# Window attention block: first norm moved into the feed-forward, input bias on ScalarE, row maxima through four 32-row matmul tiles, new orders

**Profile.** How to read it: one execution, slowest core, us unless ns; L and a number is a source line. 1 busy time by engine, 2 the same in 40 slices (tenths; PEclk the granted TensorE clock), 3 DMA queues, 4 the chain that set the end, 5 groups by cost and what they waited for, 6 DMA issues and landing times.

```text
span 1494.2 us, 45914 instructions; the slowest of 8 cores (1481.4 to 1494.2 us)
## 1 busy us (share of the span) xinstructions
PE 1116.9 (75%) x20718; PEld 542.6 (36%) x20796; DVE 1034.3 (69%) x1451; ACT 718.1 (48%) x1138; POOL 273.4 (18%) x151
## 2 busy tenths in 40 slices
PE   1466978696868788786888796878787878764973
PEld 0234343434333333334343434343434334412321
DVE  3234778777877676777778676878777777776843
ACT  0232636363636455454455453646363645444655
POOL 0212121313122222222212021131312122010000
PEclk9977989899999989899889798989898888966997
DMA  2000000000000000001010100000000000076996
GB/s 78 1 3 12 23 3 30 28 30 31 31 31 30 31 29 30 31 3 59 3 59 2 59 2 31 31 31 30 31 30 31 30 31 2 32 167 146 250 266 162
DMA packets 46646, 72.54 MB, mean 49 GB/s; under 512 B 7788, under 2 KB 42228, under 8 KB 42484
## 3 DMA queue, kind: packets, MB, share of 16 engines
q1 hardware_dynamic: 42764, 52.67, 13.1%
q10 hardware_dynamic: 3688, 16.93, 2.9%
HBM read 34.84 MB, written 33.62 MB: 46 GB/s over the span
## 4 chain that ended last, share of the span: by engine, by line
PE 50%; DVE 18%; issue 10%; POOL 7%; SPq 6%; ACT 4%; DMA 2%; ACTq 1%; another core or an unknown queue 1%; DVEq 0%; POOLq 0%
PE ps L668 8%; PE ps L681 7%; POOL rstd L392 7%; PE ps L579 6%; PE ps L602 5%; PE ps L571 5%; PE ps L516 4%; PE ps L478 4%; SPq L353 4%; DVE z L1199 3%; PE ps L542 3%; PE ps L616 2%; DVE mx L1081 2%; DVE f L1100 2%; DVE z L1151 2%
## 5 line engine op out<-in xcount | busy, mean ns | idle before, releaser
L392 POOL TENSOR_TENSOR rstd<-var,half_neg 128x32 f32<-128x32 f32 x32 | 188.6, 5892 | 650.0 <-DVE var L1061 650.0
L871 ACT ACTIVATE rows_in<-ps 128x512 f32<-128x512 f32 x256 | 132.2, 603 | 209.0 <-PE ps L579 209.0
L919 ACT ACTIVATE rows_in<-ps,hidden 128x512 f32<-128x512 f32 x256 | 156.6, 687 | 131.8 <-PE ps L668 131.4
L817 ACT ACTIVATE rows_in<-ps,vecs,qmask 128x512 f32<-128x512 f32 x128 | 99.6, 778 | 210.8 <-PE ps L516 210.8
L1081 DVE TENSOR_REDUCE mx<-ps 128x8 bf16<-128x512 f32 x256 | 164.5, 684 | 47.3 <-PE ps L548 46.8
L1100 DVE SCALAR_TENSOR_TENSOR rows_in<-rows_in,channels 128x1024 f32<-128x1024 f32 x128 | 184.4, 1441 | 3.9
L1100 DVE SCALAR_TENSOR_TENSOR f<-x,channels,f 128x1024 f32<-128x1024 f32 x128 | 183.5, 1441 | 3.3
L1199 DVE STREAM_TRANSPOSE z<-ps 128x1024 f32<-128x1024 f32 x64 | 79.9, 1248 | 127.5 <-PE ps L602 126.4
L668 PE MATMUL ps<-z,w 64*128 64x512 f32 x512 | 153.8, 727 | 6.9 <-DVE z L1151 6.9
L602 PE MATMUL ps<-rows_in,v 64*32 64x64 f32 x8192 | 110.6, 239 | 55.3 <-issue 49.7
L571 PE MATMUL ps<-bias_max,twice 128*128 128x512 f16 x256 | 80.1, 443 | 76.7 <-issue 56.0
(11 more groups left out here) (196 smaller groups left out, 1401.5 us busy)
## 6 DMA issues: line engine op xcount, KB each, us to landing
rows_out<-in_x SPq DMA_DIRECT2D x16, 1024.0 KB, 5.7
out<-rows_out SPq DMA_DIRECT2D x56, 192.0 KB
rows_in<-y_scratch SPq DMA_DIRECT2D x10, 1024.0 KB, 9.6
y_scratch<-f ACTq DMA_DIRECT2D x8, 1024.0 KB, 5.0
y_scratch<-rows_in ACTq DMA_DIRECT2D x7, 1024.0 KB, 5.1
rows_in<-y_scratch SPq DMA_DIRECT2D x3, 896.0 KB, 15.8
rows_in<-y_scratch SPq DMA_DIRECT2D x3, 768.0 KB, 16.9
out<-rows_out SPq DMA_DIRECT2D x28, 60.0 KB
```

The lines of the kernel that those rows point to most:

```text
L392: return tt(rstd[:], var[:], half_neg[:], ALU.pow).then_inc(S[signal], 1)
L871: actf(prob[:, o % 2, b, :], ps[:, s_bank + b, :], ACT.Exp).then_inc(S["exp_done"], 1)
L919: actf(hid[:, k % 2, j, :], ps[:, f_banks[j], :], ACT.Gelu, bias=b_1[:, j // 2:j // 2 + 1]).then_inc(S["gelu_done"], 1)
```

**Old kernel.**

| what | us |
|---|---|
| time, median of 3 runs (lowest to highest) | 1540.51 (1493.21 to 1581.56) |
| the profiled execution's own time | 1496.04 |
| its span | 1494.2 |
| cores of that execution, shortest and longest span | 1481.4, 1494.2 |
| TensorE matmuls busy | 1116.9 (75%) |
| VectorE busy | 1034.3 (69%) |
| ScalarE busy | 718.1 (48%) |
| GpSimd busy | 273.4 (18%) |
| issue (engine waits for nothing the profile shows), share of the chain that ended last | 10% |
| GpSimd root L392, share of the same chain | 7% |

**Task.**

```python
xn = layernorm_over_channels(x_hw, norm1_g, norm1_b)
qkv = windows_8x8(xn) @ qkv_w + qkv_b                 # 4 heads of 16 channels
attn = softmax(q @ k.T * 16 ** -0.5 + rel_pos_bias)   # 64 x 64 per window and head
x_hw = x_hw + windows_back(attn @ v) @ proj_w + proj_b
xn = layernorm_over_channels(x_hw, norm2_g, norm2_b)
ffn = gelu(xn @ ffn_w1 + ffn_b1) @ ffn_w2 + ffn_w2_b  # 64 -> 256 -> 64
y = x_hw + ffn + depthwise_conv3x3(x_hw, dw_w) + dw_b
# second layer: a 3x3 filter per channel group, with taps from the mean of y
low = sum_over_taps(reflect_pad(y) * tanh(bn(mean(y) @ conv_w.T)))
out = (low * (inside + 1) - inside * mean(y)) * lamb_l + y * (lamb_h + 1)
```

**Change tried.** The variance of the first norm of tile T+2 is taken earlier in the feed-forward of T (behind the second `up`), its root is turned before the tile's last taps, and in the rounds the spread and `apply1` of the next tile come in two pairs at the start instead of one in each round. `project_qk` alternates between two bank pairs. The addition of the projection bias to the input goes from GpSimd to ScalarE. The row maxima lie in four groups of 32 partitions, `max_rows`, and come into the scores by four more matmuls of 32 rows each; bias comes from the small `bias_s`, broadcast. The second norm's squares stand ahead of the remaining `take_v`, the last guards stand ahead of the second norm's spread, and 13 instead of 12 of the 16 half-tile taps are done in a tile's own feed-forward. The products of values with probabilities are as they were.

```diff
-CUT = 12
+CUT = 13
...
-        late = event[0] == "scale1" and event[1] > 0
-        ahead = event[0] == "mean1" and event[1] > 1
-        place = 1 if late else 4 + event[2] % 2 if ahead else event[2] % 2 + (6 if by == "squared" and event[2] < 2 else 0)
+        first, k = event[0] == "mean1", event[2]
+        if by == "ln_read":
+            place = k % 2
+        elif first:
+            place = 4 + k % 2 if event[1] > 1 else (6, 7, 0, 1)[k]
+        else:
+            place = (2, 3, 6, 7)[k]
...
-        qk_banks = (s_bank, s_bank, o_bank, s_bank)
-        v_banks = (stat_bank, stat_bank, proj_bank, proj_bank)
+        qk_banks = (s_bank, o_bank, s_bank, o_bank)
+        v_banks = (stat_bank, stat_bank, stat_bank, proj_bank)
...
-                for s in range(2):
-                    for cross in range(2):
-                        p0, c0 = 64 * (s ^ cross) + 32 * cross, 4096 * cross
-                        sp.dma_start(bias_max[64 * s + 63:64 * s + 64, c0:c0 + 4096].rearrange("p (a t) -> p a t", t=128),
-                                     mx_t[p0:p0 + 32, :]).then_inc(S["max_in"], 16)
+                for b in range(4):
+                    cross, hp = b // 2, b % 2
+                    for s in range(2):
+                        p0 = 64 * (s ^ cross) + 32 * cross + 16 * hp
+                        sp.dma_start(max_rows[32 * b + s:32 * b + s + 1, :].rearrange("p (a t) -> p a t", t=128),
+                                     mx_t[p0:p0 + 16, :]).then_inc(S["max_in"], 16)
...
-            def residual_input(t):
-                pool.wait_ge(S["ln_read"], NORM_READ["scale1", t, NCH - 1])
-                nc.gpsimd.tensor_tensor(x_ring[t % 2], x_ring[t % 2], b_p[:, 0:1].broadcast_to([128, TOK]),
-                                        ALU.add).then_inc(S["xb_ready"], 1)
...
+            def residual_input(t):
+                act.wait_ge(S["ln_read"], NORM_READ["scale1", t, NCH - 1])
+                actf(x_ring[t % 2], x_ring[t % 2], ACT.Identity, bias=b_p[:, 0:1]).then_inc(S["xb_ready"], 1)
...
-                for cross in range(2):
-                    for hp in range(2):
-                        b = 2 * cross + hp
-                        if o:
-                            pe.wait_ge(S["exp_done"], 16 * T + 4 * (o - 1) + b + 1)
-                        c0 = 4096 * cross + 1024 * o + BANK * hp
-                        mm(ps[:, s_bank + b, :], twice[:], bias_max[:, c0:c0 + BANK], start=True, stop=False,
-                           skip_group_check=True)
+                for b in range(4):
+                    if o:
+                        pe.wait_ge(S["exp_done"], 16 * T + 4 * (o - 1) + b + 1)
+                    mm(ps[:, s_bank + b, :], twice[:], bias_s[:, 2 * (b % 2):2 * (b % 2) + 2, :].rearrange(
+                        "p h n -> p (h n)").unsqueeze(1).broadcast_to([128, 4, 128]), start=True, stop=False,
+                       skip_group_check=True)
+                for b in range(4):
+                    mm(ps[:, s_bank + b, :], pick_max[32 * b:32 * b + 32, :],
+                       max_rows[32 * b:32 * b + 32, BANK * o:BANK * o + BANK], start=False, stop=False,
+                       skip_group_check=True)
...
                 scores(T, 1)
-                values(0)
-                if T == 0:
+                if T:
+                    pe.wait_ge(S["f_ready"], 4 * T)
+                    spread(0, 1)
+                    values(0)
+                    scores(T, 2)
+                    spread(2, 3)
+                    values(1)
+                else:
+                    values(0)
                     norm_stats(first_norm(1))
-                else:
-                    pe.wait_ge(S["f_ready"], 4 * T)
-                spread(0)
-                scores(T, 2)
-                values(1)
+                    scores(T, 2)
+                    values(1)
+                    spread(0, 1, 2, 3)
                 project(0)
-                spread(1)
                 scores(T, 3)
                 values(2)
                 project(1)
-                spread(2)
                 values(3)
-                spread(3)
                 project(2)
                 if more:
                     project_qk(T + 1, 0)
                     project_v(T + 1, 0)
                     project_qk(T + 1, 1)
-                    guard(T + 1, 0, 0)
                 project(3)
                 if more:
                     project_v(T + 1, 1)
+                    guard(T + 1, 0, 0)
...
                 norm_centre("mean2", T, 1, lambda k: x1_chunk(T, k))
                 if more:
-                    pe.wait_ge(S["squared"], NORM_READ["mean2", T, 1])
+                    guard(g, 1, 0)
+                norm_stats(second_norm(T), proj_bank)
+                if more:
                     project_qk(g, 2)
-                    guard(g, 1, 0)
-                norm_stats(second_norm(T))
-                if more:
+                    guard(g, 1, 1)
                     project_v(g, 2)
-                    guard(g, 1, 1)
                     project_qk(g, 3)
-                    project_v(g, 3)
                     guard(g, 2, 0)
                     guard(g, 2, 1)
+                    project_v(g, 3)
+                    guard(g, 3, 0)
+                    guard(g, 3, 1)
                     pe.wait_ge(S["v_ready"], 4 * g + 4)
                 norm_spread("scale2", T, 0)
                 norm_spread("scale2", T, 1)
                 up(T, 0)
+                if more:
+                    max_turn(g)
                 norm_spread("scale2", T, 2)
                 norm_spread("scale2", T, 3)
-                if more:
-                    guard(g, 3, 0)
                 up(T, 1)
-                if more:
-                    guard(g, 3, 1)
-                down(T, 0)
-                if more:
-                    max_turn(g)
-                up(T, 2)
                 if ahead:
                     pe.wait_ge(S["x_loaded"], 16 * T + 48)
                     pe.wait_ge(S["max_copied"], T + 2)
                     norm_centre("mean1", T + 2, 0, lambda k: x_chunk(T + 2, k))
-                down(T, 1)
+                down(T, 0)
                 if ahead:
                     norm_centre("mean1", T + 2, 1, lambda k: x_chunk(T + 2, k))
+                up(T, 2)
+                if ahead:
+                    norm_stats(first_norm(T + 2), g_bank)
+                down(T, 1)
                 up(T, 3)
                 down(T, 2)
-                if ahead:
-                    pe.wait_ge(S["gelu_done"], 16 * T + 14)
-                    norm_stats(first_norm(T + 2), o_bank)
                 if more:
                     scores(g, 0)
                 down(T, 3)
...
                     take_qk(g, 1)
+                for c in range(NCH):
+                    square("mean2", T, c)
+                if more:
                     take_v(g, 1)
...
-                normalise(0)
-                if T == 0:
+                if T:
+                    next_z(0, 1)
+                    normalise(0)
+                    next_z(2, 3)
+                else:
+                    normalise(0)
                     variance(first_norm(1))
-                if more:
-                    dve.wait_ge(S["rstd_ready"], g + 1)
-                    turn_rstd(first_norm(g), 0)
-                next_z(0)
+                    turn_first()
+                    next_z(0, 1, 2, 3)
                 normalise(1)
                 residual(T, 0)
-                next_z(1)
                 normalise(2)
                 residual(T, 1)
-                next_z(2)
-                late_taps(CUT, CUT + 1)
                 normalise(3)
-                next_z(3)
                 residual(T, 2)
-                late_taps(CUT + 1, CUT + 2)
                 residual(T, 3)
...
                 next_max(0, 0, 1)
+                late_taps(CUT, CUT + 1)
                 next_max(0, 2, 3)
+                next_max(1, 0, 1)
+                variance(second_norm(T), proj_bank)
+                late_taps(CUT + 1, HALF_TAPS)
+                next_max(1, 2, 3)
+                next_max(2, 0, 1)
...
                 split_rstd()
+                next_max(2, 2, 3)
+                next_max(3, 0, 1)
                 apply2(0)
                 apply2(1)
-                next_max(2, 2, 3)
...
+                    taps(0, 3)
+                    add_after(0, 3)
+                    taps(3, 5)
+                    if T + 1 < LAST:
+                        variance(first_norm(T + 2), g_bank)
+                    taps(5, 6)
+                    add_after(1, 6)
+                    taps(6, 9)
+                    add_after(2, 9)
+                    taps(9, 12)
+                    add_after(3, 12)
+                    if T + 1 < LAST:
+                        dve.wait_ge(S["rstd_ready"], T + 3)
+                        turn_rstd(first_norm(T + 2), 0)
+                    taps(12, CUT)
```

(127 more changed lines are left out.)

36 lines of the change are left out of this document (9 added, 27 removed).

**Effect.** Change in run time: -3.0%.

The kernel after takes 1448.27 us (median of 4 runs, 1445.21 to 1451.59). The ratio to the kernel before is 0.9699 with a 95% interval of 0.9651 to 0.9748; the profiled executions took 1496.04 us before and 1445.46 us after. The median of before, 1540.51 us, holds disturbed executions, which the ratio leaves out; the undisturbed ones took 1493.2 us. So the change gains 3.0%, about 45 us, half of what was forecast.

What follows compares the result with a forecast made beforehand. TensorE was taken to set the tile stage's time, idling in a few waits every tile; 5.3 + 4 - 2 - 2 + 1 - 1, put at 5.5 to 6.5 us, over 15 tiles took 1496 to 1405 us (1360 to 1460, 8 in 10).

Steps and rivals of the forecast that it cites:

- the first `up` starts some 2 us later: Start of the feed-forward: two row-maximum pairs and the last guards ahead of the second norm's application delay it, 2 us lost.
- The slow clock at the first `up`: First feed-forward matmul, 3.78 us at a slow clock: the later start may recover part, counted as 1 us gained.
- The wait for the first norm: Spread of the next tile's first norm: the 4.33 us wait goes, with about 1 us of slower clock, 5.3 per tile.
- Queries and last projection: Rounds: queries' wait of 1.62 us and last projection 7.0 us behind them shrink, an estimated 4 us gained per tile.
- The matmuls for the maxima: Scores: four added 32-row matmuls partly overlap, 0.3 to 1.0 us four times a tile, about 2 us lost.
- Gaps inside the value matmuls: Rounds: waits that no engine releases, such as 1.92 us, stay and may grow by 1 us as rounds are packed tighter.
- The strongest rival: Maxima matmuls serial at low clock, 7.6 us a tile, feed-forward 3 us later, rounds no shorter: about 1530 us; slower 0.05.

**Why the prediction was wrong.**

The forecast was 1405 us (1360 to 1460), 91 us less than before; 45 us came. The 1448 us measured lie near the far end of that range. The direction was right, and so was most of what was said of the rounds; the size of one cost was wrong, and the terms were added up wrongly.

- **Main cause of the outcome.** The gain comes from the first norm's roots being ready early: with that part alone undone the kernel takes 1515.5 us instead of 1448.3, and the 4 us wait ahead of the spread is back in every tile. More than half of the gain that was there (113 us with the two repairs that follow, 45 without) is lost between the root of the second norm and the first feed-forward matmul: 8.7 us before, 14.1 us after. With the last two guards put back behind the first application of the second norm and the three late taps (convolution work of VectorE) ahead of its variance, that stretch is 8.6 us and the kernel takes 1381.1 us, a ratio of 0.924 to the kernel before, where the change as made has 0.970.
- **The step that failed: "the first `up` starts some 2 us later".** It starts 5.4 us later. The estimate named the two pairs of row maxima (1.3 us each on VectorE) and the last guards, and gave no working for its 2 us. It didn't follow TensorE's own order: the spread of the second norm stands behind the last guards, each of which waits for a bank that a row maximum must free. In one tile the spread's input was there at 761.76 us, and the spread started at 767.00. With the guards alone put back the stretch is 3.9 us shorter. It also had no term for GpSimd's root, beside which VectorE now runs taps: in that tile the first of two starts at 753.34 us, the root at 753.50, and the root takes 6.4 us instead of 5.4; with the taps ahead of the variance it takes 5.44 us.
- **The slow clock at the first `up`, of which 1 us was to be recovered: almost nothing was.** The first `up` takes 3.51 us in the mean of 14 tiles where it took 3.65. In a tile where it takes 3.33 us, the granted clock of the stretch ahead of it is 0.74; in the kernel with both repairs it is 1.00, and the first `up` takes 1.99 us in every tile.
- **These two steps make up most of the miss, and an error of addition the rest.** The forecast had a net loss of 1 us here (2 later, 1 recovered). The stretch lost 5.4 us and the feed-forward, freed of the guards, gave back 1.8: a net loss of 3.6. The difference of 2.6 us times 15 tiles is 39 us. The terms of the forecast, 5.3 + 4 - 2 - 2 + 1 - 1, make 5.3 us a tile and not the 5.5 to 6.5 written there: 80 us over 15 tiles, about 1416 us, so 11 us of the 91 stood on no term. The rounds came out near their terms, 6.6 us where 5.3 + 4 - 2 - 1 = 6.3 were forecast, which takes back some 5 us. Together that is about the 43 us by which the forecast was off.
- **The wait for the first norm (5.3 us a tile): about right.** In one tile its idle time went from 4.33 to 0.94 us and the bias matmuls behind it from 1.91 to 1.04 us, 4.3 us in all; undoing that part alone costs 4.8 us a tile.
- **Queries and last projection (estimated 4 us): about right.** The queries' wait is gone and the projection follows them after 2.8 us instead of 7.0. With the early norm undone the stretch from round 1's scores to the next root is 2.5 us shorter than before, though it now also holds three sets of maxima matmuls, 1.2 us: 3.7 us in all. That is a difference of two kernels, and holds every other change in the rounds too.
- **The matmuls for the maxima (about 2 us): they cost 1.6 us**, 0.40 us for each set of four. By the Trainium skill, TensorEngine Tiling (Array Packing), section Tiling Modes, a contraction of 32 rows allows four row tiles side by side; the trace agrees, as four full ones take 1.03 us.
- **Gaps inside the value matmuls (1 us more): they grew by 0.7 us**, from 3.2 to 3.9 us a tile. They are still what makes tiles uneven: with half of these matmuls left out the gaps vanish, and the rounds' stretch is 31.2 to 32.9 us in every tile instead of 34.6 to 40.4.
- The move of the input bias to ScalarE had no term, and none was needed: put back on GpSimd, the kernel takes 1445.0 us, which can't be told from 1448.3.
- The strongest rival, maxima matmuls one after another at 1.9 us a round and 1530 us in all, didn't happen.

**What to carry to other kernels.**

When work is packed ahead of a root or another long chain on a slow engine, write out the order of every engine behind it: the item that matters is what stands directly ahead of the first consumer in its own queue, not only the sum of what was added. Filling an idle stretch pays until the filler itself waits for another engine; beyond that, it delays the consumer and here left the clock low as well. Try the parts of a packed change one at a time and then in pairs: here two repairs that were worth 1.7% each were worth 4.7% together.

**What the runs showed of the hardware that was not expected.**

- **A two-input tap that is running when GpSimd's root starts makes the root longer by 0.97 us.** The root takes 6.41 us when a tap of 1.28 us has started 0.16 us ahead of it, and 5.44 us with no tap ahead. All 2048 roots in the traces of the eight kernels fit: 1496 with a tap running at their start take 6.40 to 6.42 us, the other 552 take 5.43 to 5.45. For 136 of these a tap began later, 0.2 to 2.8 us into the root, and neither changed; in the kernel before such a tap began 1.9 us into the root of 780.93 us:

```profile
782.87 1.28 DVE L1100 SCALAR_TENSOR_TENSOR f<-x,channels,f 128x1024 f32<-128x1024 f32 x1
```

By the Trainium skill, SBUF — State Buffer, section Who interferes with whom, a VectorE instruction with two SBUF inputs contends with a GpSimd one that reads SBUF, and issue order decides which of them waits. The traces agree when the tap is first, and show no delay when it comes behind the root's start.

- **TensorE can run out of instructions in dense small matmuls.** Gaps of up to 2.6 us inside the value matmuls have no engine as releaser. In all 26 of over 1 us in the tile stage of the profiled core the matmuls go on 1.2 to 2.0 us after a 16 KB instruction transfer has landed, and the gaps vanish when half of these matmuls are left out. That they are waits for instructions is the reading of these two facts. By the Trainium skill, Runtime: NRT & Kernel Launch, section Instruction fetch mechanics, the instruction store is refilled in blocks of 16 KiB, 256 instructions, at a cost that is mostly hidden. The transfer size agrees, and here the cost is not hidden: 3.9 us of idle time a tile, and without it the rounds were 2.6 us shorter than the matmuls left out explain.
- **The clock can be kept up through the whole tile.** In a tile of the kernel with both repairs (guards and late taps moved) the granted clock is 1.00 in all three stretches (2.4 GHz throughout), where the same stretches of a tile of the kernel after have 0.74, 0.94 and 1.00. In other tiles of both kernels it falls in the rounds, where the gaps are larger: in one tile of the kernel after it is 0.87 from the scores of round 1 to the next root, 40.2 us with 4.8 us of gaps.
